# Gates in eight parts behind the tokens, the first image fetched ahead of the weights, and fewer row maxima ahead of the first image's scores

### What is the reference?

```
x = x + conv3x3(groupnorm(x), sign(weight))
t = tokens(x)                                   # (32, 3136, 64)
n = layernorm(t);  Q, K, V = n Wq, n Wk, n Wv   # 32 columns each
t = t + softmax(Q K^T / sqrt(32)) V Wo + b_o + n
m = layernorm(t);  gate = softmax(mean over images(m) Wr + br)    # one gate per token place and expert, 8 experts
t = t + sum over e of gate[:, e] * expert_e(m)  # three small layers each, batchnorm and relu between
```

### Which lines change?

Three edits.

1. **Gates.** `load_gates` becomes `load_gate`: one expert's gates, 64 partitions by 392, one DMA. The eight parts of the next piece are issued one a pair, at the third to tenth pair of a piece, behind that pair's token and residual loads; the wait for the buffer stands before the first part only. At the start of the block the eight parts of pieces 0 and 1 are issued where their two DMAs each stood.
2. **Fetch.** The first image's four loads are issued before the weights.
3. **Maxima.** In slot 1 only 3 rows of image 0's maxima (12 blocks, 84 maxima) are made, over the same places 58 to 182.66. The other 13 blocks (91 maxima) go into slot 2, from place 0.5 to 90, and image 1's 140 maxima in slot 2 start at place 96. From slot 3 on everything stands where it stood. `Place` counts uses of the banks over all slots; this only renumbers.

```
-N_M0 = 4 * CH + AHEAD * MR * MC
-N_M = 4 * CH + KB * MC
+FIRST_AHEAD, FIRST_BORDER = 3, 0.5
...
-def timeline(lag):
+def timeline(lag, ahead=AHEAD, before=AHEAD, border=BORDER):
...
-    ahead = AHEAD * MR
-    for first, count, start, end, stage in ((0, ahead, BORDER, SLOT - LAST_MAX, "prepare"), (ahead, KB - ahead, 0.5, BORDER - 6, "attend")):
+    for first, count, start, end, stage in ((0, ahead * MR, border, SLOT - LAST_MAX, "prepare"), (before * MR, KB - before * MR, 0.5, border - 6, "attend")):
...
+    usual = timeline(lag)
+    first = {1: timeline(lag, ahead=FIRST_AHEAD), 2: timeline(lag, before=FIRST_AHEAD, border=FIRST_BORDER * SLOT)}
...
-        slot(*(stage_of[n - k] if 0 <= n - k < images else None for k in range(4)))
+        slot(first.get(n, usual), *(stage_of[n - k] if 0 <= n - k < images else None for k in range(4)))
...
+                fetch(sp, 0)
                 sp.dma_start(conv_raw, conv_w.rearrange("o i a b -> o i (a b)")).then_inc(conv_loaded, 16)
...
-        def load_gates(sp, piece):
+        def load_gate(sp, piece, n):
             at = piece // CH * RW + piece % CH * CW
-            for a in range(2):
-                src = gate_dram.rearrange("(e a) n -> a e n", a=2)[a, :, at:at + CW]
-                sp.dma_start(gate_w[a * HID:(a + 1) * HID, piece % 2, :, :], src.partition_broadcast(HID)).then_inc(gates_loaded[piece % 2], 16)
+            rows = slice(n % 2 * HID, (n % 2 + 1) * HID)
+            sp.dma_start(gate_w[rows, piece % 2, n // 2, :], gate_dram[n, at:at + CW].partition_broadcast(HID)).then_inc(gates_loaded[piece % 2], 16)
...
-                    if q.pair % per_piece == 0 and q.piece + 1 < 2 * CH:
-                        sp.wait_ge(h2_ready, q.n)
-                        load_gates(sp, q.piece + 1)
                     if q.n // EP >= 2:
                         sp.wait_ge(fin_ready[q.p], q.pair // 2)
                         load_res(sp, q)
+                    turn = q.pair % per_piece - 2
+                    if 0 <= turn < EXP and 0 < q.piece and q.piece + 1 < 2 * CH:
+                        if turn == 0:
+                            sp.wait_ge(h2_ready, EP * per_piece * q.piece)
+                        load_gate(sp, q.piece + 1, turn)
```

More of the change, by code:

```diff
@@ L168, with __init__ @@
 class Place:
-    def __init__(self, slot, use, after, x_use, x_before):
-        self.slot, self.use, self.after, self.x_use, self.x_before = slot, use, after, x_use, x_before
+    def __init__(self, m_before, use, after, x_use, x_before):
+        self.m_before, self.use, self.after, self.x_use, self.x_before = m_before, use, after, x_use, x_before
     def x(self, n):
@@ L179, in m @@
     def m(self, n):
-        return n if self.slot is None else self.slot.count(N_M, N_M0 + n)
+        return self.m_before + n
     def bank(self):
-        return (self.use + (0 if self.slot is None else self.slot.c * N_M + N_M0)) % MB
+        return (self.m_before + self.use) % MB
 class Image:
@@ L212, in walk, with slot @@
 def walk(engine, images, lag, step):
-    order = timeline(lag)
-    x_total = [0]
-    def slot(normalize, prepare, attend, norms):
+    usual = timeline(lag)
+    first = {1: timeline(lag, ahead=FIRST_AHEAD), 2: timeline(lag, before=FIRST_AHEAD, border=FIRST_BORDER * SLOT)}
+    x_total, m_total = [0], [0]
+    def slot(order, normalize, prepare, attend, norms):
         stages = {"normalize": normalize, "prepare": prepare, "attend": attend, "norms": norms}
@@ L224, in slot @@
                 if kind in ("proj", "max"):
-                    uses[kind, args] = len(uses)
+                    uses[stage, kind, args] = len(uses)
                 elif kind == "blockmax":
-                    after[kind, args] = uses["max", (min(args[0] * MR + MR, KB) - 1, MC - 1)] + 1
-        at = attend if attend is not None else norms
+                    after[stage, kind, args] = uses[stage, "max", (min(args[0] * MR + MR, KB) - 1, MC - 1)] + 1
         for _, stage, kind, args in order:
@@ L231, in slot @@
                 x_use = x_uses.get((stage, "project", args[:1]) if kind == "divide" else (stage, kind, args))
-                place = Place(None if attend is None and norms is None else at, uses.get((kind, args)), after.get((kind, args)),
-                              x_use, x_total[0])
+                place = Place(m_total[0], uses.get((stage, kind, args)), after.get((stage, kind, args)), x_use, x_total[0])
                 step(stage, kind, stages[stage], place, *args)
         x_total[0] += len(x_uses)
+        m_total[0] += len(uses)
     stage_of = [Image(n) for n in range(images)]
     for n in range(images + 3):
-        slot(*(stage_of[n - k] if 0 <= n - k < images else None for k in range(4)))
+        slot(first.get(n, usual), *(stage_of[n - k] if 0 <= n - k < images else None for k in range(4)))
 def attention_phase(nc, images, x, conv_w, w_q, w_k, w_v, w_o, b_o, ident_in, block_in, pair_in, t2_dram, x2_dram, row_dram, ident, feat, xin, experts):
@@ L332, in piece, with fetch @@
             return tile[:, q * CW:(q + 1) * CW]
+        def fetch(sp, n):
+            for h in range(2):
+                sp.dma_start(xin[h * C:(h + 1) * C, :], x_flat[n]).then_inc(x_loaded, 16)
+            for h in range(2):
+                sp.dma_start(xpk[h * C:(h + 1) * C, :].rearrange("c (r w) -> c r w", w=HW), x_rows[n, h]).then_inc(xpk_loaded, 16)
         with nc.Block() as block1:
@@ L356, in step @@
                     n, par = im.c, im.parity
[L357 to L366, removed]
+                    if kind == "fetch" and n:
+                        sp.wait_ge(pad_hi, im.count(CH, 0))
+                        sp.wait_ge(pad_lo, im.count(CH, 0))
+                        sp.wait_ge(xn_ready, im.count(CH, 0))
+                        fetch(sp, n)
                     elif kind == "row":
@@ L946, in _ @@
                             sp.wait_ge(gates_stored, 16 * n + 16)
-                            load_gates(sp, piece)
+                            for e in range(EXP):
+                                load_gate(sp, piece, e)
                 sp.wait_ge(gates_stored, 16 * TURNS)
@@ L1031, in _ @@
                     if u.n % (EP * per_piece) == 0:
-                        dve.wait_ge(gates_loaded[u.piece % 2], 32 * (u.piece // 2 + 1))
+                        dve.wait_ge(gates_loaded[u.piece % 2], 16 * EXP * (u.piece // 2 + 1))
                     dve.wait_ge(l2_done, u.n + 1)
```

### What did one profiled run look like?

How to read it: one execution, slowest core, us unless ns; L and a number is a source line. 1 busy time by engine, 2 the same in 40 slices (tenths; PEclk the granted TensorE clock), 3 DMA queues, 4 the chain that set the end, 5 groups by cost and what they waited for, 6 DMA issues and landing times. The chain is left out here.

```text
span 7053.2 us, 132108 instructions
## 1 busy us (share of the span) xinstructions
PE 6827.4 (97%) x50610; PEld 3615.0 (51%) x50610; DVE 5077.8 (72%) x9184; ACT 4355.5 (62%) x9296; POOL 5472.6 (78%) x5522
## 2 busy tenths in 40 slices
PE   6999999999999999999999999999999997999999
PEld 3555555555555555555555555555555553333333
DVE  6777777777777777777777777777777762655565
ACT  1666666666666666666666666666666664555555
POOL 2888888888888888888888888888888895222222
PEclk7999999999999999999999999999999997999999
DMA  1111111111111111111111111111111002444443
GB/s 31 15 24 24 24 24 24 24 24 24 24 24 24 24 24 24 24 24 24 20 19 24 24 24 24 24 24 24 24 24 24 10 10 56 100 101 103 101 102 93
DMA packets 328980, 248.83 MB, mean 35 GB/s; under 512 B 253672, under 2 KB 311408, under 8 KB 324256
## 3 DMA queue, kind: packets, MB, share of 16 engines
q1 hardware_dynamic: 316064, 214.68, 13.7%
q0 software_dynamic: 12288, 25.71, 1.8%
HBM read 162.70 MB, written 77.59 MB: 34 GB/s over the span
## 5 line engine op out<-in xcount | busy, mean ns | idle before, releaser
L618 ACT ACTIVATE probs<-bank 128x392 f32<-128x392 f32 x6400 | 2796.9, 496 | 1887.0 <-PE bank L667 1841.0
L481 DVE TENSOR_REDUCE part_max<-bank 128x1 f32<-128x448 f32 x5600 | 3213.3, 614 | 583.9 <-PE bank L660 573.8
L660 PE MATMUL bank<-ks,qs 96*128 96x448 f32 x5600 | 2347.9, 424 | 55.3 <-DVE part_max L481 50.0
L428 POOL TENSOR_TENSOR psum<-psum,probs 128x392 f32<-128x392 f32 x2048 | 2098.6, 1025 | 318.3 <-ACT probs L618 33.1
L425 POOL TENSOR_TENSOR psum<-probs 128x392 f32<-128x392 f32 x2048 | 2099.5, 1025 | 240.9 <-ACT probs L618 229.5
L667 PE MATMUL bank<-qs,ks 97*128 97x392 f32 x6400 | 2027.4, 367 | 15.6 <-ACT probs L618 13.3
L676 PE MATMUL bank<-probs,vs 128*32 128x392 f32 x12288 | 1768.2, 507 | 34.1 <-POOL psum L428 26.6
L678 PE MATMUL bank<-psum,ones 128*32 128x392 f32 x4096 | 1740.7, 507 | 0.0
L660 PEld LDWEIGHTS bank<-ks,qs 96*128 96x128 f32 x5600 | 1065.5, 190 | 1230.8 <-DVE part_max L481 745.5
L667 PEld LDWEIGHTS bank<-qs,ks 97*128 97x128 f32 x6400 | 1191.7, 190 | 407.0 <-ACT probs L618 223.0
L985 ACT ACTIVATE h<-l_bank,xin 128x392 f32<-128x392 f32 x1024 | 639.0, 674 | 445.1 <-PE l_bank L1079 445.1
(11 more groups left out here) (126 smaller groups left out, 5740.3 us busy)
## 6 DMA issues: line engine op xcount, KB each, us to landing
xin<-in_x_dram SPq DMA_DIRECT2D x64, 784.0 KB, 8.9
xs<-x_dram SPq DMA_DIRECT2D x512, 98.0 KB, 2.5
xpk<-in_x_dram SPq DMA_DIRECT2D x64, 392.0 KB, 12.6
t_dram<-t SPq DMA_DIRECT2D x32, 784.0 KB, 5.3
x_dram<-xn SPq DMA_DIRECT2D x32, 784.0 KB, 6.9
res<-t_dram SPq DMA_DIRECT2D x256, 98.0 KB, 2.7
out_dram<-fin POOLq DMA_DIRECT2D x256, 98.0 KB, 2.8
gate_w<-gate_dram SPq DMA_DIRECT2D x16, 392.0 KB, 5.2
```

The lines of the kernel that those rows point to most:

```text
L428: add = gp.tensor_tensor(into, into, three, ALU.add)
L481: v.tensor_reduce(part_max[:, b, m:m + 1], m_bank[place.bank()][:, 0:MW], AX.X, ALU.max).then_inc(m_used, 1)
L618: s.activation(probs[:, held(c, k), :], s_bank[n % 3][:, 0:2 * QW], ACT.Exp, scale=SCALE).then_inc(p_ready, 1)
L660: mm(m_bank[place.bank()][:, 0:MW], qs[par][0:KS, b * P:(b + 1) * P], ks[par][0:KS, m * MW:(m + 1) * MW], start=True, stop=True).then_inc( ...
```

### How fast was the old version?

| | |
|---|---|
| median of 3 runs | 7050.26 us (7049.38 to 7055.04) |
| the profiled execution's own time | 7055.03 us |
| its span, first to last instruction | 7053.2 us |
| mean granted TensorE clock | 0.986 |
| busy share of PE / DVE / ACT / POOL | 97% / 72% / 62% / 78% |
| start until slot 1's first maximum | 0 to 90.5 us |
| slot 1's maxima | 90.5 to 170.6 us |
| slot 2, to its last maximum | 170.6 to 337.4 us |
| attention, with all four stages | to about 5930 us, 180 us a slot |
| experts | about 5930 to 7053 us |

### What did the forecast say?

PE was busiest overall, but the edits touch places where it is not the limit: token waits in the experts, DVE's maxima in slot 1. Gates -31, maxima -12, fetch 0 sum to -43 from 7050.26: 7007, range 6997 to 7025.

### Did it help?

Change in run time: -0.53%.

The changed kernel takes 7017.27 us (median; 7014.68 to 7023.36), the kernel before 7055.04 on the same chip (7049.38 to 7062.17): ratio 0.9947, 95% interval 0.9935 to 0.9959, or -37.8 us. The forecast was -43, which from its base of 7050.26 made 7007. The profiled execution's span went from 7053.2 to 7015.5, -37.7.

| event | after | before | apart |
|---|---|---|---|
| slot 1's first maximum | 85.57 | 90.53 | -5.0 |
| last row maximum of slot 1 | 135.5 | 170.4 | -34.9 |
| last row of image 1's maxima stored, end of slot 2's maxima | 326.94 | 337.60 | -10.7 |
| first tokens of the experts | 5925.10 | 5932.85 | -7.8 |
| tokens of pair 2 | 5963.23 | 5970.32 | -7.1 |

A forecast was written before the change was run, and what follows sets the result against it.

The forecast's parts named there:

- cover of 1.42 us: Experts: SP's room behind the residual before the next pair's tokens are due; a gate part's issue of 0.63 us fits.
- SP's gaps growing: Experts: sign that the gates' forecast is wrong, if SP's gaps grow at a piece's third to tenth pair.
- its two bounds: Start: fetch costs 0, or 5 us on the chain if weights wait for the `xpk` copies and land near 34.
- four us of cover: Start: last weights, issued 5.2 us later, land at about 25, still ahead of DVE's signs at 29.33.
- 87.6 against 72.9, +14.7: Slot 2, second part: DVE becomes the bound, 86.8 us of work plus 0.8 of waits for the divisions.
- The first part: Slot 2 before place 96: 14 more maxima, 2.9 us on PE, at most 7.5 on DVE; taken as 3.
- Net of the maxima: Slots 1 and 2 together: -30.0 + 3 + 15 = -12 us, between -20.9 and 0.
- PE does not keep the pace: Rival, slot 2: PE keeps the pace, banks and DVE's gaps absorb more; -52 us, 6998; chance 0.10.
- the maxima do little more than change place: Rival, slot 2: preparation steps queue on DVE behind added maxima, the 30.0 us are spent again; -31, 7019; chance 0.11.
- the parts push the tokens: Rival, experts: slow issues take up the 1.42 us, half of 30.2 us comes back; -28, 7022; chance 0.05.
- the weights come just in time: Rival, start: the weights come late, +5 us, 7012; chance 0.05.
- the clock's fall: Rival, slot 2's second part: PE, paced by DVE, drops to 1.2 GHz; +28 us, 7078; chance 0.03.

The follow-up runs named there:

- e5: Changed kernel, but DVE reads only 224 of the 448 columns for the 140 maxima in slot 2's second part; ran once, in 7004.34 us.
- e2: The moved maxima alone, against the kernel before; 7043.52 us, ratio 0.9991.

### Why was the prediction right, and where it was not?

- **Gates, -31 forecast, -30.7 in the trace, -29.8 alone.** Right in size and reason: at 8.21 us a pair, 125 pairs would take 1026.25, and they take 1026.92. The cover of 1.42 us was used up for four of the 48 parts, where the residual ahead of them was slow. That is the sign of being wrong that the forecast had named, SP's gaps growing, but it came to 0.2 us each and PE never waited. At the start of the experts two lots of eight parts, 4.92 us each, cost nothing.
- **Fetch, 0 forecast, +0.2 measured.** The result is right, the value in between is not, and the zero is in part luck. The copies were to put the weights off by 5.2 us and did so by 10.8, because SP stood 6.65 us behind them. The weights went out until 27.95, where the forecast had them landed near 25. That is between its two bounds, but of the four us of cover nothing was left: in three of nine profiles PE's first matmul is released by a weight load, which the forecast had named as a sign of being wrong, at the 29.3 that DVE's signs allow anyway.
- **Slot 1, -30.0 forecast and measured.** The last row maximum stood at 135.5 instead of 140.6 and the padded copy was done at 120.0 instead of 125, both only by the chance 5.0 us of the start.
- **Slot 2, +18 forecast, +24.3 in the trace (+22.8 in the run without the fetch).** The step that failed is "87.6 against 72.9, +14.7". Both works in it were right: DVE 86.8 forecast, 86.9 measured; PE 79.1 forecast, 79.15 measured once DVE was out of the way. Wrong was that they would lie over each other but for 0.8 us. DVE's waits for PE's maxima, 7.6 us before, were taken as filled by the added work, so that DVE would have no idle time; but 4.6 to 5.4 us of such waits stand in the part now. With the clock at 1.00 it takes 93.0, 5.4 over the 87.6, and 4.6 of these are the waits; the short fall of the clock adds some 0.6. The first part, +3 forecast, took +3.8, or +2.9 in the run without the fetch.
- **The waits.** There are 19 in the second part before, in the changed kernel and without the fetch alike, and in each trace 18 of them are ended by the max matmul that PE makes right behind a visit to the values. What would remove them stays open: more maxima ahead of a visit did not, and the run with smaller matmuls could not tell because the clock fell.
- **The sum.** -43 against -37.8, or 7007 against 7017.27. Net of the maxima, -12 was forecast and -6.3 measured alone; the profiled execution hides this, since its chance 5.0 us at the start make the distance at the end of slot 2 -10.7. Against the repeated profile of the kernel before, which starts as early, the distance is -6.0 at the end of slot 2 and -33.0 over the span (7015.5 against 7048.5); by medians the single parts add to -35.9, and without the fetch it is -37.2. So the change is worth some 33 to 37 us, and most of the forecast's miss is the waits of slot 2.
- **Rivals.** PE does not keep the pace (e5), the maxima do little more than change place (e2: -6.3, with an interval that just reaches 0; in its trace slot 1 gives 30.0 and slot 2 takes 24.3), the parts push the tokens by 0.2 us four times and PE not at all, the weights come just in time. Of the clock's fall the changed kernel has a short dip (0.93 and 0.90 in two stretches of 10 us), and the kernel with half of PE's columns two long ones.

### What carries over to other kernels?

Where two engines feed each other through a few buffers in a fixed order and both are near full, add to the longer work a good part of the waits that the trace already shows: here 87.1 us of work took 93.0, with 4.6 of the 7.6 us of waits still there. A load belongs at a place in its queue where its wait is already past and its issue fits ahead of what is due next; here, by one trace, that was worth nine tenths of the gates' gain, and the size the rest. A chance difference at the start of one profile can make a wrong term look right, so check a sum by its stretches, and by a second profile of the kernel before.

### What did the runs show of the hardware?

- The moment at which PE's matmuls reach full speed in image 0's convolutions lay between about 50 and 67 us in 14 executions that are alike until then; it moves everything after by up to 5 us. The granted clock in the stretches reads 1.00 there all the time, and only the durations show it (twelve convolution matmuls 4.26 or 2.5 us), so that it is the clock is likely but not shown.
- Taking work from PE can cost time: in one execution with 224 instead of 448 columns in 140 matmuls the clock fell to 0.50 for stretches of 10 us and slot 2 grew from 191.3 to 195.5.
- A load issued behind two 784 KB and two 392 KB copies held SP for 6.65 us instead of 0.57, and for 6.66 in the kernel with the fetch alone.
